# Causal attention: the product that normalises the probabilities on GpSimd, and a new order of the work around it

## The chip, the cores and the metric

One core of a Trainium2 chip runs the whole program in one launch. The metric is the device time of one execution in microseconds (us). The core has five engines with queues of their own: TensorE (PE, its weight loads PEld), VectorE (DVE), ScalarE (ACT), GpSimd (POOL) and SyncE (SP), which wait for each other by semaphores only.

## The reference

128 samples of 8192 numbers pass through a convolutional tokeniser with self-attention, then four residual layers, each on a layer norm of its input `h` of shape 128 samples x 128 tokens x 64: attention with L1-distance scores, a routed feed-forward layer, causal attention, and a mixture of eight experts. The change touches only the causal attention (`_L1_attn_ref`), with `b` = 128 samples, `t` = 128 tokens, `e` = 64 and `h` = 8 heads:

```
q = (x @ Wq + bq).reshape(b, t, h, e)
k = (x @ Wk + bk).reshape(b, t, h, e)
v = (x @ Wv + bv).reshape(b, t, h, e)
scores = jnp.einsum('bihe,bjhe->bhij', q, k) / jnp.sqrt(jnp.asarray(e, jnp.float32))
scores = jnp.where(j >= i, -jnp.inf, scores)
scores = jnp.where(i == 0, 0.0, scores)
att = jax.nn.softmax(scores, axis=-1)
att = jnp.where(i == 0, 0.0, att)
out = jnp.einsum('bhij,bjhe->bihe', att, v).reshape(b, t, h * e)
return out @ Wu + bu
```

Query token 0 sees nothing, so its row of `att` is zero; `later` is the column that is 0 for token 0 and 1 elsewhere. Everything is float32.

## The kernel before

`h` stays in SBUF for the whole program. `causal_attention` goes through the samples in 32 groups of four (`CG`), one sample per step; step b (0 to 3) of group n has the sample number t = 4n + b. Each engine runs its own list of steps, written out for the first and last groups and as a loop over two groups between them (`run`). There is no planner: the order on each engine is the order of the `if` blocks in its `step`, and `wait_ge` holds a queue until a semaphore has reached a count. All matrix results lie in the eight PSUM banks `PS`.

In step t TensorE does, in this order: the scores of sample t + 2 into banks 2 and 3 (L1615); the eight transposes of the probabilities of sample t into banks 4 and 5 (L1623); a quarter of the q and k projection of a later group into banks 0 and 1 (L1638); in step 1 the transposes of the normed input (L1646), in step 2 the output projection of the group before (L1655), in step 3 its transposes back (L1662); the values of sample t, that is probabilities times v, into bank 6 (L1671); and at the end of steps 1 and 3 the v projection of two samples, also into banks 0 and 1 (L1682). Banks 0 and 1 thus carry q and k in each step and v between steps 1 and 2 and between 3 and 0: the next user waits until the copy out is done (`qk_kept`, `v_kept`).

VectorE in step t: the reciprocal of the eight row sums (L1507) once ScalarE's exponentials of sample t are done; the product of the 128x1024 probabilities with `later` and the reciprocals (L1509), for which TensorE's transposes wait; the copy of xT (step 2) or uT (step 3); the mask added to the scores of sample t + 2 (L1525); their row maxima (L1528); in steps 0 and 2 the copy of q and k with scale and bias (L1531); in step 3 the two additions into `h` (L1536, L1538); the start of a later group's layer norm in step 1 (L93 to L102) and its end in step 3 (L107, L1545). GpSimd does only the root of the norm, once per group (L112).

ScalarE in step t: the copy of the values of sample t - 1 out of bank 6 (`outT`, L1568); in steps 0 and 2 the copy of v for two samples (L1572); five of the eight exponentials of sample t + 1, each with its row sums (L1558; `EARLY`); the copy of the transposed probabilities (`prT`, L1581); in steps 1 and 3 the copy of q and k (L1585); the other three exponentials. `pr`, `sc`, `nmax` and `tot` have two buffers each, by the parity of the sample; `prT` has one.

## Time and profile before

| | us |
|---|---|
| median of three executions | 5727.82 (5720.6 to 5733.72) |
| the profiled execution, its own time | 5738.94 |
| its span in the profile | 5737.2 |
| mean granted clock of TensorE | 0.988 of full speed |
| busy over the span: PE, DVE, ACT, POOL | 5411.8, 5246.7, 5091.1, 172.9 |
| the causal attention: first scores to the last addition into `h` | 4670.5 to 5445.4 |

A row of a timeline gives the start in us from the start of the span, the duration, the engine, the line and what is written from what; in square brackets stands how long the engine had been idle before and what released it. Durations of one engine may overlap a little, since the next instruction starts while the last results of the one before are on their way; so the time an instruction takes of its engine is read from its start to the next one's start. "Idle before" in the groups by line is the sum of such idle time.

### The profile page before, as it was taken

What the parts mean: (1) busy time and instruction counts of PE and PEld (TensorE: products, weight loads), DVE (VectorE), ACT (ScalarE), POOL (GpSimd) and SP (SyncE); (2) the same over time, 40 slices, a digit from 0 to 9 for tenths busy, and PEclk for the clock granted to TensorE, in tenths of its full rate; (3) what the DMA queues carried; (4) which work ended last, traced back from release to release, by engine and by line L of the source; (5) the groups of instructions that cost most, each with busy time, mean ns of one, the idle gap of its engine ahead of it and who ended that gap; (6) DMA issues with size and microseconds to landing.
All of it is one profiled execution on the core that took longest, in us unless ns stands there. A gap on an engine that the chain in (4) does not pass through costs nothing. (4 is left out here: it accounts for less than half of the span.)

```text
span 5737.2 us, 133488 instructions
## 1 busy us (share of the span) xinstructions
PE 5411.8 (94%) x50198; PEld 2232.2 (39%) x50198; DVE 5246.7 (91%) x8804; ACT 5091.1 (89%) x7326; POOL 172.9 (3%) x173
## 2 busy tenths in 40 slices
PE   7979999999999999999999999999999879999878
PEld 3433333333333333333333333333333556666533
DVE  5879999999999999999999999999999769999786
ACT  2579999999999999999999999999999659999844
POOL 1100000000000000000000000000000210000020
PEclk9989999999999999999999999999999989999989
DMA  7912222222222222222222222222222100000000
GB/s 139 150 49 72 74 69 67 66 77 67 68 69 70 76 68 66 67 76 68 69 69 69 77 66 68 68 77 68 69 69 69 62 1 0 0 0 0 1 12 19
DMA packets 402341, 342.67 MB, mean 60 GB/s; under 512 B 64722, under 2 KB 373970, under 8 KB 383954
## 3 DMA queue, kind: packets, MB, share of 16 engines
q1 hardware_dynamic: 401362, 332.86, 22.9%
q8 instruction: 410, 6.72, 0.5%
q10 hardware_dynamic: 384, 1.57, 0.2%
q14 instruction: 185, 1.52, 0.1%
HBM read 181.14 MB, written 153.11 MB: 58 GB/s over the span
## 5 line engine op out<-in xcount | busy, mean ns | idle before, releaser
L1278 ACT ACTIVATE arena<-l_qs,l1w_nxh 128x1024 f32<-128x1024 f32 x3712 | 3897.8, 1140 | 99.5 <-PE banks L1298 96.1
L1298 PE MATMUL banks<-arena,l1w_window 128*32 128x512 f32 x32768 | 3599.5, 594 | 62.0 <-DVE arena L1234 31.3
L1234 DVE TENSOR_SCALAR arena<-l_qs,l1w_xT 128x1024 f32<-128x1024 f32 x4480 | 3084.0, 745 | 84.3 <-PE banks L1298 84.2
L1298 PEld LDWEIGHTS banks<-arena,l1w_window 128*32 128x32 f32 x32768 | 1023.2, 110 | 2493.0 <-issue 2190.1
L1558 ACT ACTIVATE ca_pr<-ca_sc,ca_nmax 128x128 f32<-128x128 f32 x1024 | 397.6, 399 | 4.7 <-DVE ca_nmax L1528 4.7
L1142 DVE SCALAR_TENSOR_TENSOR banks<-banks,l_xterm,l_terms 128x128 f32<-128x128 f32 x768 | 222.4, 350 | 0.0
L1160 DVE TENSOR_TENSOR l1w_a<-l1w_a,l_den 128x512 f32<-128x512 f32 x256 | 175.4, 685 | 44.3 <-issue 44.3
L1558 ACT ACTIVATION_READ_ACCUMULATOR ca_pr<-ca_sc,ca_nmax 128x1 f32 x1024 | 203.5, 199 | 0.0
L1623 PE MATMUL banks<-arena,ca_pr 128*128 128x128 f32 x1024 | 140.7, 280 | 60.8 <-DVE ca_pr L1509 60.7
L1166 DVE STREAM_TRANSPOSE l_aT<-l1w_a 128x512 f32<-128x512 f32 x256 | 180.2, 704 | 0.1
L1149 DVE TENSOR_REDUCE l_den<-l1w_a 128x4 f32<-128x516 f32 x256 | 174.9, 683 | 4.1 <-ACT l1w_a L1253 4.1
L1509 DVE SCALAR_TENSOR_TENSOR ca_pr<-ca_pr,arena,ca_tot 128x1024 f32<-128x1024 f32 x128 | 164.5, 1285 | 4.5
L1253 ACT ACTIVATE l1w_a<-banks 128x512 f32<-128x512 f32 x256 | 148.8, 581 | 18.2 <-DVE banks L1142 18.2
L1528 DVE TENSOR_REDUCE ca_nmax<-ca_sc 128x8 f32<-128x1024 f32 x128 | 156.2, 1220 | 4.4
L1525 DVE TENSOR_TENSOR ca_sc<-banks,arena 128x1024 f32<-128x1024 f32 x128 | 155.9, 1218 | 3.4 <-PE banks L1615 2.6
L1671 PE MATMUL banks<-ca_prT,ca_v 128*64 128x128 f32 x2048 | 138.5, 277 | 20.8 <-ACT ca_prT L1581 20.7
L1638 PE MATMUL banks<-ca_xT,arena 64*128 64x256 f32 x1024 | 149.8, 412 | 7.1 <-DVE ca_k L1531 3.8
L112 POOL TENSOR_TENSOR rt_ln_rstd<-rt_ln_var,rt_ln_minus_half 128x8 f32<-128x8 f32 x16 | 26.4, 1653 | 4213.6 <-DVE rt_ln_var L102 4213.6
L1133 DVE TENSOR_TENSOR l_v<-banks,l1w_bv 128x1024 f32<-128x1024 f32 x128 | 152.2, 1189 | 0.0
L1615 PEld LDWEIGHTS banks<-ca_k,ca_q 64*128 64x128 f32 x2048 | 131.7, 190 | 42.0 <-issue 41.6
L1615 PE MATMUL banks<-ca_k,ca_q 64*128 64x128 f32 x2048 | 144.3, 281 | 0.8 <-issue 0.8
L1623 PEld LDWEIGHTS banks<-arena,ca_pr 128*128 128x128 f32 x1024 | 110.4, 141 | 83.9 <-DVE ca_pr L1509 80.3
(268 smaller groups left out, 4369.7 us busy)
## 6 DMA issues: line engine op xcount, KB each, us to landing
l_bounce<-l1w_a SPq DMA_DIRECT2D x1024, 64.0 KB, 2.1
l_eT<-l_bounce SPq DMA_DIRECT2D x256, 256.0 KB, 3.2
l_by_query<-l_aT SPq DMA_DIRECT2D x1024, 64.0 KB, 2.5
l_aS<-l_by_query SPq DMA_DIRECT2D x64, 1024.0 KB, 4.9
arena<-tok_bounce SPq DMA_DIRECT2D x96, 128.0 KB, 7.3
l1w_xT<-l_x SPq DMA_DIRECT2D x128, 64.0 KB, 4.0
arena<-in_x_rows_dram SPq DMA_DIRECT2D x56, 128.0 KB, 4.7
tok_bounce<-tok_h SPq DMA_DIRECT2D x16, 257.0 KB, 3.8
```

The source lines that it names most:

```text
L1142: nc.vector.scalar_tensor_tensor(out=logits, in0=logits, scalar=xterm[:, bank, c:c + 1], in1=terms[:, c // 2], op0=ALU.subtract, op1=ALU.add)\
L1149: nc.vector.tensor_reduce(den[:, slot, :], a[:, slot, :, 0:T + 1], AX.X, ALU.add).then_inc(s.total, 1)
L1160: nc.vector.tensor_tensor(e, e, spread(den[:, slot, :], 2, T), ALU.mult).then_inc(s.norm, 1)
L1166: nc.vector.transpose(aT[:, slot].rearrange("p a (c k) -> p c a k", c=QUADS), a[:, slot, :, 0:T].rearrange("p c (a r) -> p c a r", r=32)). ...
L1234: nc.vector.tensor_scalar(tiles[:, m, c, :], qs[:, j, :], xT[:, j, 0, key:key + 1], 0.0, ALU.subtract, ALU.max).then_inc(s.tile_vector, 1)
L1278: nc.scalar.activation(tiles[:, m, c, :], qs[:, j, :], ACT.Abs, scale=0.5, bias=nxh[:, j, key:key + 1]).then_inc(s.tile_scalar, 1)
L1298: mm = nc.tensor.matmul(PS[32 * c:32 * c + 32, bank % 2, :], window[:, hh, BANK_QUADS - 1 - kq:BANK_QUADS - 1 - kq + 32], tiles[:, m, :, h ...
L1509: nc.vector.scalar_tensor_tensor(out=pr[:, e], in0=pr[:, e], scalar=later[:, 0:1], in1=spread(tot[:, e], 2, TOK), op0=ALU.mult, op1=ALU.mult)\
L1528: nc.vector.tensor_reduce(nmax[:, e], sc[:, e], AX.X, ALU.max, negate=True).then_inc(s.nmax, 1)
L1558: last = nc.scalar.activation(pr[:, e, c, :], sc[:, e, c, :], ACT.Exp, bias=nmax[:, e, c:c + 1], accum_out=tot[:, e, c:c + 1])
L1615: mm = nc.tensor.matmul(PS[:, 2 + a, hp * TOK:(hp + 1) * TOK], q[rows, kslot, hp, kb % 2, kb // 2, :], k[rows, kslot, hp, kb % 2, kb // 2, ...
L1623: mm = nc.tensor.transpose(PS[:, 4 + c // 4, (c % 4) * TOK:(c % 4 + 1) * TOK], pr[:, b % 2, c, :], ident[:])
```

## The change

- GpSimd now multiplies the probabilities of sample t with the reciprocals, in place, and VectorE only makes the reciprocals and multiplies those, 128x8, with `later` (new semaphore `inverse`).
- `pr` has four buffers instead of two. ScalarE's exponentials of sample t + 1 wait for transposes of sample t - 3 instead of t - 1.
- TensorE does the transposes of the probabilities after the other work of the step, and the values of sample t - 1 just before them. Only the v projection still follows, in steps 1 and 3.
- ScalarE copies `prT` of sample t - 1 at the start of step t, then `outT` of sample t - 2.
- The copy of v out of PSUM moves from ScalarE to VectorE, in steps 0 and 2 behind the reciprocals.
- VectorE copies q and k in steps 1 and 2 (ScalarE in 0 and 3), and does so ahead of the row maxima; `EARLY` is 3.
- The start of the layer norm is cut in two: sum and centring at the end of step 0, squares and variance at the end of step 1. GpSimd's root comes in step 2 behind its product.

```diff
 def layer_norm_start(dve, nc, n, src, b, s):
+    layer_norm_centre(dve, nc, n, src, b, s)
+    layer_norm_variance(dve, nc, n, b, s)
...
-        pr = p.sb("pr", [P, 2, HEADS, TOK])
+        pr = p.sb("pr", [P, CG, HEADS, TOK])
...
-        QK_ON_VECTOR = (0, 2)
-        EARLY = 5
+        QK_ON_VECTOR = (1, 2)
+        EARLY = 3
...
-                with pool.Fori(0, CGROUPS) as g:
-                    layer_norm_root(pool, nc, g, ln, s)
+
+                def step(n, slot, b):
+                    t = CG * n + b
+                    if there(t):
+                        e = b % 2
+                        pool.wait_ge(s.inverse, t + 1)
+                        nc.gpsimd.tensor_tensor(pr[:, b], pr[:, b], spread(tot[:, e], 2, TOK), ALU.mult).then_inc(s.norm, 1)
+                    if there(CG * (n + 3)) and b == 2:
+                        layer_norm_root(pool, nc, n + 3, ln, s)
+
+                run(pool, step)
...
                         dve.wait_ge(s.recip, t + 1)
-                        nc.vector.scalar_tensor_tensor(out=pr[:, e], in0=pr[:, e], scalar=later[:, 0:1],
-                                                       in1=spread(tot[:, e], 2, TOK), op0=ALU.mult, op1=ALU.mult)\
-                            .then_inc(s.norm, 1)
+                        nc.vector.tensor_scalar(tot[:, e], tot[:, e], later[:, 0:1], None, ALU.mult).then_inc(s.inverse, 1)
+                    if there(CG * n) and b % 2 == 0:
+                        dve.wait_ge(s.v_psum, 2 * n + b // 2 + 1)
+                        nc.vector.tensor_copy(v[:, slot, b:b + 2, :], PS[:, 0:2, :]).then_inc(v_kept[b // 2], 1)
...
-                        dve.wait_ge(s.masked, t + 3)
-                        nc.vector.tensor_reduce(nmax[:, e], sc[:, e], AX.X, ALU.max, negate=True).then_inc(s.nmax, 1)
                     if there(t + QK_AHEAD) and b in QK_ON_VECTOR:
                         for (dst, src, col), scale in zip(keep_qk(dve, n, slot, b), (D ** -0.5, 1.0)):
                             nc.vector.tensor_scalar(dst, src, scale, col, ALU.mult, ALU.add).then_inc(qk_kept[b], 1)
+                    if there(t + 2):
+                        e = b % 2
+                        dve.wait_ge(s.masked, t + 3)
+                        nc.vector.tensor_reduce(nmax[:, e], sc[:, e], AX.X, ALU.max, negate=True).then_inc(s.nmax, 1)
...
+                    if there(CG * (n + 3)) and b == 0:
+                        layer_norm_centre(dve, nc, n + 3, h[:, bass.ds(CG * (n + 3), CG), :], ln, s)
                     if there(CG * (n + 3)) and b == 1:
-                        layer_norm_start(dve, nc, n + 3, h[:, bass.ds(CG * (n + 3), CG), :], ln, s)
+                        layer_norm_variance(dve, nc, n + 3, ln, s)
...
                     if there(t - 1):
-                        oslot, ob = (slot, b - 1) if b else (1 - slot, CG - 1)
-                        act.wait_ge(s.o_psum, t)
-                        act.wait_ge(s.uT_psum, count(n - 1 if b else n - 2))
+                        act.wait_ge(s.prT_psum, t)
+                        act.wait_ge(s.o_psum, count(t - 1))
+                        nc.scalar.activation(prT[:], PS[:, 4:6, :].rearrange("p a (h t) -> p (a h) t", t=TOK),
+                                             ACT.Copy).then_inc(s.prT, 1)
+                    if there(t - 2):
+                        oslot, ob = (slot, b - 2) if b > 1 else (1 - slot, b + 2)
+                        act.wait_ge(s.o_psum, t - 1)
+                        act.wait_ge(s.uT_psum, count(n - 1 if b > 1 else n - 2))
                         nc.scalar.activation(outT[:, oslot, :, ob, :], PS[:, 6, :].rearrange("p (a t) -> p a t", t=TOK),
                                              ACT.Copy).then_inc(s.outT, 1)
-                    if there(CG * n) and b % 2 == 0:
-                        act.wait_ge(s.v_psum, 2 * n + b // 2 + 1)
-                        nc.scalar.activation(v[:, slot, b:b + 2, :], PS[:, 0:2, :], ACT.Copy).then_inc(v_kept[b // 2], 1)
                     if there(t + 1):
                         act.wait_ge(s.nmax, t + 2)
-                        act.wait_ge(s.prT_psum, count(t))
+                        act.wait_ge(s.prT_psum, count(t - 2))
                         act.wait_ge(s.norm, count(t))
                         exponentials(t, b, range(0, EARLY))
-                    if there(t):
-                        act.wait_ge(s.prT_psum, t + 1)
-                        act.wait_ge(s.o_psum, t)
-                        nc.scalar.activation(prT[:], PS[:, 4:6, :].rearrange("p a (h t) -> p (a h) t", t=TOK),
-                                             ACT.Copy).then_inc(s.prT, 1)
...
-                    if there(t):
-                        pe.wait_ge(s.norm, t + 1)
-                        pe.wait_ge(s.prT, t)
-                        for c in range(HEADS):
-                            mm = nc.tensor.transpose(PS[:, 4 + c // 4, (c % 4) * TOK:(c % 4 + 1) * TOK], pr[:, b % 2, c, :],
-                                                     ident[:])
-                        mm.then_inc(s.prT_psum, 1)
...
-                    if there(t):
-                        pe.wait_ge(s.prT, t + 1)
-                        if b % 2 == 0:
-                            pe.wait_ge(v_kept[b // 2], n + 1)
-                        pe.wait_ge(s.outT, t)
+                    if there(t - 1):
+                        vslot, vb = (slot, b - 1) if b else (1 - slot, CG - 1)
+                        pe.wait_ge(s.prT, t)
+                        if vb % 2 == 0:
+                            pe.wait_ge(v_kept[vb // 2], n + 1)
+                        pe.wait_ge(s.outT, count(t - 1))
...
+                    if there(t):
+                        pe.wait_ge(s.norm, t + 1)
+                        pe.wait_ge(s.prT, t)
+                        for c in range(HEADS):
+                            mm = nc.tensor.transpose(PS[:, 4 + c // 4, (c % 4) * TOK:(c % 4 + 1) * TOK], pr[:, b, c, :],
+                                                     ident[:])
+                        mm.then_inc(s.prT_psum, 1)
```

The waits of the q and k projection are as before: in steps 0 and 2 it waits for the copy of v that the last v projection filled banks 0 and 1 with, in steps 1 and 3 for the q and k copy of the step before.

## Rows read from the trace of the kernel before

**Rows 1.** Stretches: length; busy (instructions) of PE, PEld, DVE, ACT, POOL; granted clock.
```profile
5000.00:5100.00 100.00, 89.90 (x896) 64.49 (x892) 92.79 (x132) 94.14 (x331) 5.03 (x5) 1.00 0.00 0
```

**Rows 2.** Groups by line, 4400 to 5400 us: busy, mean ns, idle before, releaser.
```profile
L1623 PE MATMUL banks<-arena,ca_pr 128*128 128x128 f32 x968 | 132.2, 279 | 56.9 <-DVE ca_pr L1509 56.9
```

**Rows 3.** The timeline, all engines: start us, duration us, engine, line, operation.
```profile
5005.00 1.94 PE L1655 MATMUL banks<-ca_outT,arena 128*64 128x512 f32 x8
...
5006.77 1.04 PE L1671 MATMUL banks<-ca_prT,ca_v 128*64 128x128 f32 x16
...
5007.74 1.16 PE L1615 MATMUL banks<-ca_k,ca_q 64*128 64x128 f32 x16
...
5008.83 1.09 PE L1623 MATMUL banks<-arena,ca_pr 128*128 128x128 f32 x8
...
5009.86 1.13 PE L1638 MATMUL banks<-ca_xT,arena 64*128 64x256 f32 x8
...
5010.92 0.66 PE L1662 MATMUL banks<-arena,ca_uT 128*128 128x128 f32 x4
...
5011.51 1.09 PE L1671 MATMUL banks<-ca_prT,ca_v 128*64 128x128 f32 x16
...
5011.75 0.68 ACT L1585 ACTIVATE ca_k<-banks,arena 128x512 f32<-128x512 f32 x1
...
5012.32 0.40 ACT L1558 ACTIVATE ca_pr<-ca_sc,ca_nmax 128x128 f32<-128x128 f32 x1
...
5012.53 1.13 PE L1682 MATMUL banks<-arena,ca_xT 64*128 64x512 f32 x4
...
5013.47 0.59 ACT L1568 ACTIVATE ca_outT<-banks 128x512 f32<-128x512 f32 x1
5013.49 1.06 PE L1615 MATMUL banks<-ca_k,ca_q 64*128 64x128 f32 x16
...
5013.61 0.20 DVE L1507 RECIPROCAL ca_tot<-ca_tot 128x8 f32<-128x8 f32 x1 [0.34 <-ACT ca_pr L1558]
5013.85 1.28 DVE L1509 SCALAR_TENSOR_TENSOR ca_pr<-ca_pr,arena,ca_tot 128x1024 f32<-128x1024 f32 x1
5013.95 1.02 ACT L1572 ACTIVATE ca_v<-banks 128x1024 f32<-128x1024 f32 x1
5014.85 0.41 ACT L1558 ACTIVATE ca_pr<-ca_sc,ca_nmax 128x128 f32<-128x128 f32 x1
5015.05 1.22 DVE L1525 TENSOR_TENSOR ca_sc<-banks,arena 128x1024 f32<-128x1024 f32 x1
...
5015.19 1.09 PE L1623 MATMUL banks<-arena,ca_pr 128*128 128x128 f32 x8 [0.64 <-DVE ca_pr L1509]
...
5017.44 0.74 DVE L1531 TENSOR_SCALAR ca_q<-banks,arena 128x512 f32<-128x512 f32 x1
```

**Rows 4.** The timeline: GpSimd's work, once per group, and the norm's variance.
```profile
5001.00 1.01 POOL L112 TENSOR_TENSOR ca_ln_rstd<-ca_ln_var,ca_ln_minus_half 128x4 f32<-128x4 f32 x1 [22.86 <-DVE ca_ln_var L102]
...
5023.72 0.42 DVE L98 TENSOR_TENSOR ca_ln_sq<-ca_ln_xc 128x256 f32<-128x256 f32 x1
...
5024.63 0.17 DVE L102 TENSOR_SCALAR ca_ln_var<-ca_ln_var 128x4 f32<-128x4 f32 x1
...
5024.88 1.01 POOL L112 TENSOR_TENSOR ca_ln_rstd<-ca_ln_var,ca_ln_minus_half 128x4 f32<-128x4 f32 x1 [22.87 <-DVE ca_ln_var L102]
```

**Rows 5.** The timeline in the experts stage: a 128x1024 GpSimd product beside VectorE.
```profile
5513.44 2.37 POOL L1791 TENSOR_TENSOR h<-h,ex_ln_xn 128x1024 f32 x1 [14.20 <-DVE ex_ln_xn L107]
5513.49 1.28 DVE L1886 TENSOR_TENSOR ex_scaled_hid<-ex_hid,banks 128x512 f32<-128x512 f32 x2 [0.25 <-ACT ex_hid L1917]
```

**Rows 6.** One line's instructions: count, duration min/median/max in ns, first and last start.
```profile
L1886 DVE TENSOR_TENSOR ex_scaled_hid<-ex_hid,banks x128: 678/680/690, 5483.8 to 5725.5; 128x512 f32<-128x512 f32 x128
```

**Rows 7.** The same view of the GpSimd copies in the routed stage.
```profile
L884 POOL COPY arena<-rtw_wr x64: 396/399/871, 4487.0 to 4622.9; 128x258 f32 x64
```

**Rows 8.** The timeline beside four of these copies.
```profile
4505.94 0.89 DVE L107 TENSOR_TENSOR rt_ln_xn<-rt_ln_xc,rt_ln_rstd 128x512 f32<-128x512 f32 x1
```

More of the change, by code:

```diff
@@ L91, in layer_norm_start, with layer_norm_centre @@
 def layer_norm_start(dve, nc, n, src, b, s):
+    layer_norm_centre(dve, nc, n, src, b, s)
+    layer_norm_variance(dve, nc, n, b, s)
+def layer_norm_centre(dve, nc, n, src, b, s):
     nc.vector.tensor_reduce(b.sum[:], src, AX.X, ALU.add).then_inc(s.ln_sum, 1)
@@ L96, in layer_norm_start, with layer_norm_variance @@
                                    op0=ALU.mult, op1=ALU.add).then_inc(s.ln_centred, 1)
+def layer_norm_variance(dve, nc, n, b, s):
     dve.wait_ge(s.ln_centred, n + 1)
@@ L1437, in causal_attention @@
         s = p.sems(LN_SEMS + "warm scaled bvT_psum bvT const_psum bu_row bias biased x_psum xT qk_psum v_psum scores "
-                   "masked nmax exp recip norm prT_psum prT o_psum outT uT_psum uT u_psum half_added added")
+                   "masked nmax exp recip inverse norm prT_psum prT o_psum outT uT_psum uT u_psum half_added added")
         qk_kept = [p.sem(f"qk_kept{b}") for b in range(CG)]
@@ L1557, in exponentials @@
                     for c in heads:
-                        last = nc.scalar.activation(pr[:, e, c, :], sc[:, e, c, :], ACT.Exp, bias=nmax[:, e, c:c + 1],
+                        last = nc.scalar.activation(pr[:, (b + 1) % CG, c, :], sc[:, e, c, :], ACT.Exp, bias=nmax[:, e, c:c + 1],
                                                     accum_out=tot[:, e, c:c + 1])
@@ L1671, in step @@
                             mm = nc.tensor.matmul(PS[64 * a:64 * a + 64, 6, hp * TOK:(hp + 1) * TOK],
-                                                  v[:, slot, b, c * D:(c + 1) * D], prT[:, HEAD_ORDER.index(c), :],
+                                                  v[:, vslot, vb, c * D:(c + 1) * D], prT[:, HEAD_ORDER.index(c), :],
                                                   start=True, stop=True)
                         mm.then_inc(s.o_psum, 1)
+                    if there(t):
[5 more added lines that the diff above has]
+                        mm.then_inc(s.prT_psum, 1)
                     if b % 2 and there(CG * (n if b == 1 else n + 1)):
```

## The prediction

> **What bounds the kernel now.** I read the stretches first, then the groups by line, then the timeline of one group of four samples. Only the causal attention changes, and it repeats itself: GpSimd's root, once per group, starts at 5001.00 and at 5024.88 [rows 4], so a group takes 23.88 us, and 32 groups make up the stage. In that stage the stretch view has PE at 89.9%, DVE at 92.8% and ACT at 94.1% busy, POOL at 5%, with the full clock granted [rows 1]. No engine is the bound alone; each waits for another in turn, so a sum of busy time doesn't decide and the chain has to be walked. What the reader sees in the groups by line: TensorE's transposes (L1623) stood idle 56.9 us in all, every bit of it for the product L1509 [rows 2], that is about 1.9 us per group. In the timeline the reciprocals start 0.14 after ScalarE has gone on to its next instruction (13.47 to 13.61), the product 0.24 later, it takes 1.28, and the transposes start 0.06 behind it, after 0.64 of idle TensorE [rows 3].
>
> **What each thing takes of its engine**, from start to next start [rows 3]. TensorE: scores 1.09, transposes 1.03, q and k projection 1.06, values 1.02, v projection 0.96, output projection 1.77, its transposes back 0.59; the two transposes of the normed input I put at 0.3 (two of the eight that take 1.03, with their start). Per group 4 x 4.20 + 2 x 0.96 + 1.77 + 0.59 + 0.3 = 21.4. ScalarE: `outT` 0.48, a 128x1024 copy 0.90 (that is `v`, and `prT` has the same shape), half a q and k copy 0.57, an exponential with its sums 0.385 (three between 12.32 and 13.47). A finished group of matmuls ends 0.06 past the next one's start; with 0.05 of handoff I put 0.1 to 0.11 between TensorE and whoever waits.
>
> **The change part by part.**
>
> The product. VectorE loses 1.28 less 0.08 of overlap, 1.2 per sample, 4.8 per group. The trace has a GpSimd product of the same size, 128x1024, at 2.37 [rows 5]. One operand is now a broadcast of eight numbers, which no row shows; the bounds are 1.6 (the one-input copies at 399 ns for 258 columns [rows 7], times four) and 5.2 (2.37 times 871/399, the longest of these copies over the usual one). I take 2.37, the row of the same shape and kind. The chain from the reciprocals to the transposes was 1.58 (13.61 to 15.19 [rows 3]). It becomes 0.24, plus 0.17 for the 128x8 product, as L102, plus 0.08 for GpSimd's start behind it (24.80 to 24.88 [rows 4]), plus 2.37, plus 0.1, in sum 3.0. That is 1.4 longer, and whether it costs is a matter of what TensorE does meanwhile. As for VectorE itself beside it: two DVE products with one operand in PSUM and one in SBUF start 0.05 behind the GpSimd product and take 1.28 together [rows 5], and that line's longest is 690 ns with a median of 680 [rows 6]. So I charge nothing for the mask addition and the copies from PSUM that now run beside GpSimd.
>
> Against that stands a rule. A DVE norm product with both operands in SBUF beside the copies took 0.89 [rows 8], and the copies themselves reach 871 ns with a median of 399 [rows 7]. The Trainium skill (SBUF — State Buffer, "Who interferes with whom") says that a DVE instruction with two SBUF inputs and a GpSimd instruction that reads SBUF shut each other out for the whole instruction. The trace agrees that something is held up. By the rule each meeting would cost up to 2.37; by the walk below there is none, since the norm's two-operand instructions come at the end of VectorE's steps 0, 1 and 3, over 3.5 us behind the reciprocals, and the product is over after 2.9.
>
> The v copy. ScalarE loses 2 x 0.90, VectorE gains 2 x 1.2 (the mask addition takes 1.22 for the same 1024 columns from PSUM [rows 3]; ScalarE's 1.02 is the lower bound, and the added mask operand can only have made the row longer). VectorE's sum per group falls by 4.8 - 2.4 - 4 x 0.1 = 2.0. But banks 0 and 1 are needed by the q and k projection, which in steps 0 and 2 now follows the scores directly; the transposes that used to lie between are gone to the end. The v projection ends 0.17 into the scores (12.53 + 1.13 against 13.49), so even a VectorE at rest would hold TensorE until 0.17 + 0.05 + 1.22 + 0.06 = 1.50, where the scores take 1.07: 0.43 of new idle time, twice per group. Behind this waiting projection stand the values and the transposes, and behind those ScalarE's `prT`.
>
> The other edits. Four `pr` buffers take away a wait for transposes that would otherwise bite with them at the end of the step; the norm in two halves and the maxima behind the q and k copy only reorder VectorE. I cost these at nothing as long as VectorE is ahead; in the clock of the walk below it is free at 10.5 for the reciprocals of 11.84, and at 28.4 for those of 29.2. GpSimd's root now waits in step 2 behind a product: that is over at 19.7, the root at 20.8, and VectorE wants it at the end of step 3, about 27.5. No DMA is issued or moved in this stage.
>
> **The walk through one group.** Zero is the start of TensorE's scores in step 3. That is a good place to start, because step 2 is long on TensorE (with the 1.77) and short on ScalarE, which has been idle and starts step 3 by the transposes.
> 1. ScalarE starts `prT` at 0.11; 0.90 + 0.48 + 8 x 0.385 + 1.14 = 5.60, so it is free at 5.71. TensorE in step 3: 1.09 + 1.06 + 0.59 + 1.02 + 1.03 + 0.96 = 5.75, scores of step 0 start there.
> 2. Reciprocals of sample 0 at 5.85, copy of v at 6.20 (0.24 and 0.1 for the two small ones), done and seen at 7.48. The projection should have begun at 6.82: 0.66 idle.
> 3. The projection is seen by ScalarE at 7.48 + 1.06 + 0.1 = 8.64; its q and k copy in step 0 would have been ready at 5.71 + 0.90 + 0.48 + 1.15 = 8.24. Then 1.14 and five exponentials, 1.92: 11.70.
> 4. Reciprocals of sample 1 at 11.84, product, transposes at 14.84. TensorE was at 10.6 at the end of step 0 and would have been there at about 14.1: 0.17 of idle for `outT` and 0.55 for the product.
> 5. Transposes and v projection, 1.99: scores of step 2 at 16.83. VectorE is free at 16.8 (0.34 + 1.14 + 1.32 + 1.13 and 1.08 for the norm's variance from 23.72 to 24.80 [rows 4]), copies v at 17.17, done and seen at 18.45: 0.54 idle.
> 6. Projection 1.06, output projection 1.77, values 1.02, transposes 1.03: 23.33, the next step 3.
>
> In the other two places the product is early enough: sample 0's is there at 8.85, wanted at 9.6; sample 2's at 19.8, wanted at 22.3; sample 3's starts a microsecond ahead of step 3. So a group takes 23.33, of it 21.4 work of TensorE and 1.93 idle (0.66, 0.17, 0.55, 0.54), against 23.88 with 2.5 idle. Most of what the moved transposes gain is given back at the v copy and at sample 1's product.
>
> **The sum.** 0.55 x 31 periods is 17 us. The ends cost: first and last sample have a chain 1.4 longer with nothing beside it, together some 2 us. Net 15. Against the profiled execution: 5738.94 - 15 = 5724. That execution lies 11 above the median shown, so the predicted time is 5727.8 - 15 = 5713, a gain of 0.26%. About 0.2% (11.5 us, thus 5716.4) is what a measurement can tell from no change.
>
> **The rivals.**
>
> *The product is hidden at sample 1 too.* If GpSimd doesn't read the broadcast operand anew for each element, the product comes near the copies' 1.6. From 1.83 down the 0.55 of step 1 is gone, no more: 5713 - 17 = 5696. For it speaks that nothing in the trace has such an operand; against it, that the only rows of two inputs stand at 2.37. The Trainium skill (GPSIMD Engine Reference, "3.1 Elementwise — side-by-side cycle accounting") puts a two-input product at about 2.6 cycles per element for the shared read port; by it one gets an estimate of 2.2 us and more for 1024, so it doesn't speak for this rival.
>
> *Slower: product and mask addition hold each other up.* Place: steps 0 and 1, where the mask addition or the copy of v starts within GpSimd's 2.37. Price: the product longer by one of these, 1.22: at sample 1 all of it, at sample 0 1.22 less the 0.7 it has to spare, 1.7 per group, less the 0.55 gained, 1.2 x 31 = 36 and 2 for the ends: 5766. It decides from a product of 2.9 on, where the gain is gone. For it: the copies that doubled [rows 7]. Against: the pair that didn't [rows 5, 6]. If the norm's halves should meet a product after all, it is the same rival at a similar price.
>
> *No change.* VectorE comes later than walked: two waits of small instructions per step, each a roundtrip, and the v copy behind them. From 0.35 per group the gain is under the limit; at 0.5, 5725. For it: three engines above 90% before, and a step 1 on VectorE that ends in the very moment it is needed. Against: VectorE's 2.0 per group less.
>
> **How the numbers follow.** The forecast 0.50, its own range 5704 to 5723 (0.35 to 0.85 per group), the larger part, 0.36, over the limit of faster. Hidden product 0.16, slower by the hold-up 0.20, no change 0.14 (0.12 within the limit, 0.02 above). Faster 0.36 + 0.16 = 0.52, same 0.14 + 0.12 = 0.26, slower 0.22. The range reaches down to 5692, just past the hidden product, and up to 5742, into the nearer part of the hold-up; some 0.05 lie below, 0.15 above.
>
> **What would show it.** GpSimd's root every 23.3 us; its product at 2.35 to 2.4 in every step; the q and k projection idle 0.5 to 0.7 in steps 0 and 2 with the v copy as releaser; transposes idle only in step 1, released by GpSimd, 0.5 long; L1525 still 1.22. Wrong: a product of 2.9 or more, or under 1.8; idle at the transposes in three of four steps; a period outside 23.0 to 23.6.

## The result, and the profile after

The changed kernel takes 5722.1 us (median of 20 runs, 5715.8 to 5728.3), the kernel before on the same chips 5733.0 (20 runs, 5720.6 to 5741.0). The ratio is 0.9982, 95% interval 0.9976 to 0.9988: faster by 10.8 us or 0.18%, which is just inside the 0.2% that I had set as what one can tell. Forecast was a gain of 15 us, 0.26%. The interval of the gain, 7 to 14 us, leaves that out by a little. Of the 9 us between the forecast 5713 and 5722, 4 are this shortfall; the other 5 are the kernel before, whose median over 20 runs lies that much above the three I had. The time came near by luck: two terms of the sum were wrong, and they missed in opposite directions.

The profiled execution spans 5719.8 us, 17.4 less than the one before. Only about half of that is the change's: the causal attention stage began at 4637.19 instead of 4644.90 though nothing ahead of it differs, and from GpSimd's first instruction of the stage to its first of the next the stage takes 794.4 us instead of 803.3. The table divides it at the reciprocals of the 128 samples (their starts, read from both timelines):

| us | before | after | difference |
|---|---|---|---|
| start of the stage to sample 16 | 129.94 | 129.92 | 0.0 |
| samples 16 to 112 | 573.06 | 569.50 | -3.6 |
| per group of four in that part | 23.88 | 23.73 | -0.15 |
| samples 112 to 127 | 87.65 | 80.52 | -7.1 |
| last reciprocals to the next stage | 12.69 | 14.46 | +1.8 |
| the stage | 803.3 | 794.4 | -8.9 |

I had forecast 0.55 per group, 17 us in all, and 2 us lost at the ends. It is 0.15 per group, and the two ends together gained 5.3. All of the 7.1 of samples 112 to 127 lies behind sample 121: from its reciprocals to those of sample 127 it takes 27.4 us instead of 34.5.

The stretch view of the changed kernel, over the same 100 us as [rows 1] (the columns are those of that row):

```profile
5000.00:5100.00 100.00, 89.15 (x910) 65.06 (x906) 83.77 (x141) 86.64 (x324) 34.36 (x21) 1.00 0.00 0
```

VectorE and ScalarE are relieved, from 92.8% to 83.8% and from 94.1% to 86.6%. TensorE is about as busy as before, 89.2% for 89.9%. The granted clock is full.

The groups by line, 4400 to 5400 us as in [rows 2] (busy, mean ns, idle before, releaser):

```profile
L1498 POOL TENSOR_TENSOR ca_pr<-ca_pr,ca_tot 128x1024 f32<-128x1024 f32 x124 | 235.3, 1898 | 472.7 <-DVE ca_tot L1525 472.7
...
L1649 PE MATMUL banks<-ca_xT,arena 64*128 64x256 f32 x1024 | 143.7, 400 | 76.4 <-DVE ca_xT L1532 42.6 <-DVE ca_v L1528 29.2 <-ACT ca_k L1603 2.9
...
L1691 PE MATMUL banks<-arena,ca_pr 128*128 128x128 f32 x984 | 134.5, 279 | 0.5 <-POOL ca_pr L1498 0.5
L1683 PE MATMUL banks<-ca_prT,ca_v 128*64 128x128 f32 x1952 | 132.0, 277 | 12.7 <-ACT ca_outT L1594 11.9 <-ACT ca_prT L1588 0.8
```

The transposes (now L1691) have gone from 56.9 us of idle time to 0.5. More than all of it has come back one block higher, at the projection (L1649): 76.4, in two parts, behind VectorE's copy of v and behind its copy of xT. The larger part is xT's, and it was not in my walk. From 4780 to 5340 us, where both kernels run their full pattern, the idle times of all TensorE lines add up to 55.4 us before and 64.7 us after, 2.36 and 2.74 per group of four. So TensorE waits more than before, and it is its work per group that has fallen, by 0.5: in steps 1 and 3 scores and projection take 1.00 and 0.96, with no transposes between them. The product takes 1898 ns, not 2370.

The timeline from one step 3 to the next, as [rows 3] (start us, duration us):

```profile
5022.23 1.16 PE L1633 MATMUL banks<-ca_k,ca_q 64*128 64x128 f32 x16
...
5027.78 1.06 PE L1633 MATMUL banks<-ca_k,ca_q 64*128 64x128 f32 x16
...
5027.95 1.02 ACT L1588 ACTIVATE ca_prT<-banks 128x1024 f32<-128x1024 f32 x1
...
5028.33 0.23 DVE L1525 TENSOR_SCALAR ca_tot<-ca_tot,arena 128x8 f32<-128x8 f32 x1
5028.47 1.22 DVE L1528 COPY ca_v<-banks 128x1024 f32<-128x1024 f32 x1
5028.64 1.90 POOL L1498 TENSOR_TENSOR ca_pr<-ca_pr,ca_tot 128x1024 f32<-128x1024 f32 x1 [5.08 <-DVE ca_tot L1525]
...
5029.83 1.14 PE L1649 MATMUL banks<-ca_xT,arena 64*128 64x256 f32 x8 [0.99 <-DVE ca_v L1528]
...
5031.01 0.69 ACT L1603 ACTIVATE ca_q<-banks,arena 128x512 f32<-128x512 f32 x1 [0.40 <-PE banks L1649]
...
5034.77 1.90 POOL L1498 TENSOR_TENSOR ca_pr<-ca_pr,ca_tot 128x1024 f32<-128x1024 f32 x1 [4.23 <-DVE ca_tot L1525]
...
5035.72 1.09 PE L1683 MATMUL banks<-ca_prT,ca_v 128*64 128x128 f32 x16 [0.38 <-ACT ca_outT L1594]
...
5036.74 1.09 PE L1691 MATMUL banks<-arena,ca_pr 128*128 128x128 f32 x8
...
5038.73 1.06 PE L1633 MATMUL banks<-ca_k,ca_q 64*128 64x128 f32 x16
...
5039.11 0.17 DVE L109 TENSOR_SCALAR ca_ln_var<-ca_ln_var 128x4 f32<-128x4 f32 x1
5039.19 0.20 DVE L1523 RECIPROCAL ca_tot<-ca_tot 128x8 f32<-128x8 f32 x1
...
5039.56 1.22 DVE L1528 COPY ca_v<-banks 128x1024 f32<-128x1024 f32 x1
...
5040.69 0.42 DVE L1532 COPY ca_xT<-banks 128x256 f32<-128x256 f32 x1
...
5041.17 1.13 PE L1649 MATMUL banks<-ca_xT,arena 64*128 64x256 f32 x8 [1.38 <-DVE ca_xT L1532]
...
5045.99 1.16 PE L1633 MATMUL banks<-ca_k,ca_q 64*128 64x128 f32 x16
```

On the clock of the walk, zero at 5022.23: ScalarE is free at 5.72 (walk 5.71); the projection of step 0 starts at 7.60 (7.48) with the copy of v as releaser; the copies of q and k at 8.78 (8.64); sample 1's product at 12.54, over at 14.44, and the transposes at 14.51 (14.84) without a wait; the scores of step 2 at 16.50 (16.83); but the projection of step 2 starts only at 18.94 (18.45), with 1.38 of idle time, released by xT. What follows is as walked, and the next step 3 is at 23.76 (23.33).

### The profile page after: what moved, and what is told of

The parts are those of the page before. It is cut to its first block and busy times, and to the rows that moved or that the text cites. A ratio compares the mean times of both kernels' runs of the same rounds, so it can differ in the third digit from the quotient of the medians.

```text
span 5719.8 us, 133684 instructions
## 1 busy us (share of the span) xinstructions
PE 5382.3 (94%) x50178; PEld 2223.6 (39%) x50198; DVE 5172.9 (90%) x8868; ACT 5026.6 (88%) x7262; POOL 414.4 (7%) x301
## 5 line engine op out<-in xcount | busy, mean ns | idle before, releaser
L1498 POOL TENSOR_TENSOR ca_pr<-ca_pr,ca_tot 128x1024 f32<-128x1024 f32 x128 | 242.9, 1898 | 483.6 <-DVE ca_tot L1525 483.6
L1649 PE MATMUL banks<-ca_xT,arena 64*128 64x256 f32 x1024 | 143.7, 400 | 76.4 <-DVE ca_xT L1532 42.6
L1588 ACT ACTIVATE ca_prT<-banks 128x1024 f32<-128x1024 f32 x128 | 130.0, 1016 | 90.5 <-PE banks L1691 90.5
L1140 DVE TENSOR_TENSOR l_v<-banks,l1w_bv 128x1024 f32<-128x1024 f32 x128 | 152.5, 1191 | 0.0
L1691 PE MATMUL banks<-arena,ca_pr 128*128 128x128 f32 x1024 | 139.9, 279 | 0.5 <-POOL ca_pr L1498 0.5
```

Source lines behind the costliest of these rows:

```text
L1498: nc.gpsimd.tensor_tensor(pr[:, b], pr[:, b], spread(tot[:, e], 2, TOK), ALU.mult).then_inc(s.norm, 1)
```

## The experiments

Four theories were at stake for the lost 0.4 per group: VectorE's lateness in step 2, xT, the product's latency, and ScalarE. Each kernel's period is read from the reciprocals of samples 16 to 112, as in the table above; it is a mean over 24 groups of one profiled execution, which in the changed kernel are 23.68 to 23.77 long.

### The variance of the norm in step 0

```diff
-                    if there(CG * (n + 3)) and b == 1:
+                    if there(CG * (n + 3)) and b == 0:
                         layer_norm_variance(dve, nc, n + 3, ln, s)
```

> The changed kernel with the norm's squares and variance moved from the end of VectorE's step 1 to the end of step 0. Theory A (my walk, mended by the trace of the changed kernel): in step 2 TensorE's q and k projection waits for VectorE, which is late because step 1 ends with the variance (reciprocals 0.46 us behind the end of the exponentials). Step 0 has 1.28 us idle on VectorE, enough for 1.05. So the period of a group falls from 23.73 to 23.2, some 15 us in all, ratio to the kernel before about 0.9955. Rival B (ScalarE or TensorE sets step 2 anyway): the period stays within 0.1 of 23.73, ratio 0.998.

Period 23.22; 5709.8 us, ratio 0.9960 (0.9946 to 0.9974). Step 2 in its timeline:

```profile
5009.81 0.20 DVE L1523 RECIPROCAL ca_tot<-ca_tot 128x8 f32<-128x8 f32 x1 [0.40 <-ACT ca_pr L1579]
5009.85 1.06 PE L1633 MATMUL banks<-ca_k,ca_q 64*128 64x128 f32 x16
...
5010.19 1.22 DVE L1528 COPY ca_v<-banks 128x1024 f32<-128x1024 f32 x1
...
5011.32 0.41 DVE L1532 COPY ca_xT<-banks 128x256 f32<-128x256 f32 x1
...
5011.79 1.13 PE L1649 MATMUL banks<-ca_xT,arena 64*128 64x256 f32 x8 [0.88 <-DVE ca_xT L1532]
```

The reciprocals now wait for the exponentials instead of the other way round, v is copied 0.34 after the scores have started (0.83 in the changed kernel: 5038.73 to 5039.56), and the projection's idle time is 0.88 instead of 1.38. Theory A holds: 23.22 for the 23.2 expected. It also shows xT: the copy of v is over at 5011.41, and TensorE waits until xT is over at 5011.73.

### The copy of v ahead of the reciprocals, and both

```diff
+                    if there(CG * n) and b % 2 == 0:
+                        dve.wait_ge(s.v_psum, 2 * n + b // 2 + 1)
+                        nc.vector.tensor_copy(v[:, slot, b:b + 2, :], PS[:, 0:2, :]).then_inc(v_kept[b // 2], 1)
                     if there(t):
                         e = b % 2
                         dve.wait_ge(s.exp, t + 1)
...
-                    if there(CG * n) and b % 2 == 0:
-                        dve.wait_ge(s.v_psum, 2 * n + b // 2 + 1)
-                        nc.vector.tensor_copy(v[:, slot, b:b + 2, :], PS[:, 0:2, :]).then_inc(v_kept[b // 2], 1)
```

> The changed kernel with VectorE's copy of v ahead of the reciprocals in steps 0 and 2 instead of behind them. Theory A (the idle time of the projection hangs on when the copy of v starts; the reciprocals behind it have slack): projection of step 0 about 0.55 us earlier, period 23.2, ratio about 0.9955; TensorE's transposes of step 0 then wait about 0.3 for GpSimd. Rival B (the reciprocals and the product behind them are what is late): the later reciprocals cost as much as the copy gains, period 23.7 or more, ratio 0.998 or above.

Period 23.30; 5714.6 us, ratio 0.9968 (0.9956 to 0.9980). A gain again, near what theory A had. Its trace shows where: the projection of step 0 waits 0.43 us instead of 0.99, and that of step 2 still waits 1.40, released by xT.

> Both of these edits on the changed kernel: variance in step 0, copy of v ahead of the reciprocals. Theory A: the two gains are in different places and add to about 0.8 of a group's 23.73 us: period 22.9, ratio about 0.993. Rival B (one bound behind both, ScalarE's steps 3 and 0): no more than the better one of the two alone, period 23.2.

Period 23.12; 5706.1 us, ratio 0.9957 (0.9943 to 0.9971). Here theory A missed: the two do not add, the pair is only 0.1 better than the better one alone. Rival B's number nearly came (no more than the better one, 23.2), but not for its reason, ScalarE: the rows show a wait for xT. Step 2 in its timeline:

```profile
5004.81 1.06 PE L1633 MATMUL banks<-ca_k,ca_q 64*128 64x128 f32 x16
...
5005.03 1.22 DVE L1522 COPY ca_v<-banks 128x1024 f32<-128x1024 f32 x1 [0.63 <-PE banks L1701]
...
5006.17 0.19 DVE L1526 RECIPROCAL ca_tot<-ca_tot 128x8 f32<-128x8 f32 x1
...
5006.40 0.23 DVE L1528 TENSOR_SCALAR ca_tot<-ca_tot,arena 128x8 f32<-128x8 f32 x1
5006.53 0.42 DVE L1532 COPY ca_xT<-banks 128x256 f32<-128x256 f32 x1
...
5007.01 1.13 PE L1649 MATMUL banks<-ca_xT,arena 64*128 64x256 f32 x8 [1.14 <-DVE ca_xT L1532]
```

VectorE is now early (0.63 of idle time before the copy of v), but xT stands behind the two small instructions, so the projection starts at 7.01 though v is out at 6.25. Most of what the earlier copy wins in step 2 is lost to xT. This is the wait that I had missed, by itself.

### xT on ScalarE

Both edits, and in step 2:

```diff
-                        dve.wait_ge(s.x_psum, n + 3)
-                        dve.wait_ge(s.v_psum, count(2 * (n + 1)))
-                        nc.vector.tensor_copy(xT[:, slot].rearrange("p a t -> p (a t)"), PS[:, 7, 0:CG // 2 * TOK])\
-                            .then_inc(s.xT, 1)
...
+                    if there(CG * (n + 2)) and b == 2:
+                        act.wait_ge(s.x_psum, n + 3)
+                        act.wait_ge(s.v_psum, count(2 * (n + 1)))
+                        nc.scalar.activation(xT[:, slot].rearrange("p a t -> p (a t)"), PS[:, 7, 0:CG // 2 * TOK],
+                                             ACT.Copy).then_inc(s.xT, 1)
```

> The changed kernel with the norm's variance in step 0, VectorE's copy of v ahead of the reciprocals, and the copy of xT in step 2 on ScalarE, behind its copy of prT. Theory A: of the idle time of the projection in step 2, the part beyond the copy of v itself is the copy of xT, which stands behind v and two small instructions on VectorE; in the trace of the kernel with the first two edits the projection starts at 5007.01, the copy of v is over at 5006.25. ScalarE has 3 us of idle time ahead of step 3. So the period falls by 0.7 from 23.12 to 22.4, the ratio to about 0.992. Rival B (ScalarE's 0.3 to 0.4 more in step 2 delays the exponentials of sample 3 and with them step 3): 23.1 or more.

Period 22.51; 5685.7 us (5674.1 to 5688.7), ratio 0.9914 (0.9901 to 0.9928).

```profile
4999.59 1.04 ACT L1583 ACTIVATE ca_prT<-banks 128x1024 f32<-128x1024 f32 x1
4999.91 1.06 PE L1633 MATMUL banks<-ca_k,ca_q 64*128 64x128 f32 x16
...
5000.13 1.23 DVE L1522 COPY ca_v<-banks 128x1024 f32<-128x1024 f32 x1 [0.63 <-PE banks L1701]
5000.49 0.40 ACT L1588 ACTIVATE ca_xT<-banks 128x256 f32<-128x256 f32 x1
...
5001.27 0.19 DVE L1526 RECIPROCAL ca_tot<-ca_tot 128x8 f32<-128x8 f32 x1
...
5001.50 1.13 PE L1649 MATMUL banks<-ca_xT,arena 64*128 64x256 f32 x8 [0.53 <-DVE ca_v L1522]
...
5006.43 1.02 ACT L1583 ACTIVATE ca_prT<-banks 128x1024 f32<-128x1024 f32 x1 [1.98 <-PE banks L1691]
```

The projection starts 0.14 after the end of the copy of v and has waited 0.53, for the copy of v alone. ScalarE did the 0.40 in time that it had idle: it still waits 1.98 for step 3. In the pair, 0.62 lay between 6.39 (the end of v and the same 0.14) and 7.01; taken away, it brings 0.61 per group. This version beats both kernels, by 46 us or 0.9% against before.

### The product back on VectorE

```diff
-                        nc.vector.tensor_scalar(tot[:, e], tot[:, e], later[:, 0:1], None, ALU.mult).then_inc(s.inverse, 1)
+                        nc.vector.scalar_tensor_tensor(out=pr[:, b], in0=pr[:, b], scalar=later[:, 0:1],
+                                                       in1=spread(tot[:, e], 2, TOK), op0=ALU.mult, op1=ALU.mult)\
+                            .then_inc(s.norm, 1)
```

> The changed kernel with the product back on VectorE, as one instruction with the column of zeros and ones; all the rest of the change stays, and GpSimd does only the root. Theory A (VectorE's lateness at the copies of v is what costs): each step of VectorE is 1.06 us longer, the period grows by 2 us or more to about 26, ratio about 1.010 to 1.013. Rival B (the product's latency counts, which is about 1 us shorter here): the period stays near 23.9, ratio 1.000.

Period 29.0; 5881.8 us, ratio 1.0263 (1.0249 to 1.0277): theory A in kind, but twice the size. Two stretches of it (the columns as in [rows 1]):

```profile
5000.00:5029.00 29.00, 22.01 (x232) 16.04 (x228) 26.14 (x38) 22.54 (x87) 2.01 (x2) 1.00 0.00 0
5029.00:5060.00 31.00, 25.64 (x214) 17.77 (x214) 24.20 (x34) 20.50 (x78) 1.01 (x1) 0.83 0.00 0
```

The projection of step 2 in the first and in the second stretch:

```profile
5003.90 1.14 PE L1647 MATMUL banks<-ca_xT,arena 64*128 64x256 f32 x8 [2.98 <-DVE ca_xT L1530]
...
5030.73 2.08 PE L1647 MATMUL banks<-ca_xT,arena 64*128 64x256 f32 x8 [2.98 <-DVE ca_xT L1530]
```

The groups that ran at the full clock take 26.9 us, near the forecast 26. But the projection of step 2 has 2.98 us of idle TensorE in one piece here, and in about three groups of four the granted clock falls for a while (to 0.83 over the second stretch), and the same matrix products take 2.08 instead of 1.14; those groups take 28.5 to 30.8. The mean is 29.0. So by this reading 3.2 of the 5.3 us per group are VectorE's work, and the rest is the clock. Without the product on GpSimd the rest of the change makes the kernel slower.

### Only the product on GpSimd

The kernel before with GpSimd's product as in the change, on `pr[:, e]`, with VectorE's 128x8 product ahead of it and the norm's root behind it in step 2; all else is as it was.

> The kernel before with only the product moved to GpSimd (and the root of the norm behind it in step 2); the order of TensorE, the two buffers, v and the copies of q and k stay as they were. Theory A (in the old order the product's latency stands bare before the transposes): the chain from the reciprocals to the transposes is 2.5 us instead of 1.58, in four places per group, of which three were waiting already: the period grows from 23.88 by 2.5 to 3.5 us, ratio about 1.016. Rival B (VectorE's 4 us less per group pays for it): period at or below 23.9, ratio 1.000 or less.

Period 26.51; 5817.8 us, ratio 1.0154 (1.0138 to 1.0169). In its groups by line:

```profile
L1630 PE MATMUL banks<-arena,ca_pr 128*128 128x128 f32 x1024 | 139.9, 279 | 155.9 <-POOL ca_pr L1491 152.5
```

Theory A: the transposes wait 152.5 us for GpSimd. Neither half of the change is worth anything without the other: the product alone costs 2.6 per group, the rest without it 5.2 (3.0 at the full clock), together they gain 0.15.

### The copy of v back on ScalarE

```diff
-                    if there(CG * n) and b % 2 == 0:
-                        dve.wait_ge(s.v_psum, 2 * n + b // 2 + 1)
-                        nc.vector.tensor_copy(v[:, slot, b:b + 2, :], PS[:, 0:2, :]).then_inc(v_kept[b // 2], 1)
...
+                    if there(CG * n) and b % 2 == 0:
+                        act.wait_ge(s.v_psum, 2 * n + b // 2 + 1)
+                        nc.scalar.activation(v[:, slot, b:b + 2, :], PS[:, 0:2, :], ACT.Copy).then_inc(v_kept[b // 2], 1)
```

> The changed kernel with the copy of v back on ScalarE, in steps 0 and 2 behind prT and outT. Theory A: the projection waits for a copy that now starts 1.4 us into ScalarE's step, 0.5 us later in step 0 and, with ScalarE's step 0 longer by 0.9, about 0.7 later in step 2: period 24.4, ratio about 1.002. Rival B (VectorE is what is late, and is relieved by 1.1 us twice per group): period 23.3, ratio 0.996.

Period 24.32; 5741.0 us, ratio 1.0019 (1.0010 to 1.0029). Theory A. In its timeline the projection of step 0 starts 2.63 after the scores (5005.65 to 5008.28), in the changed kernel 2.05 (5027.78 to 5029.83). So in this kernel the copy does belong on VectorE, by 0.6 per group.

### A dense second operand for the product

```diff
-                        nc.gpsimd.tensor_tensor(pr[:, b], pr[:, b], spread(tot[:, e], 2, TOK), ALU.mult).then_inc(s.norm, 1)
+                        nc.gpsimd.tensor_tensor(pr[:, b], pr[:, b], wqk.rearrange("p a (h t) -> p (a h) t", t=TOK), ALU.mult).then_inc(s.norm, 1)
```

> The changed kernel with GpSimd's second operand taken from 1024 different columns of a weight tile instead of the eight reciprocals, so the probabilities are not normalised; everything else is the same. Theory A (a broadcast operand is cheaper to read): the product takes 2.36 us instead of 1.90, and since the projection of step 2 waits for VectorE and not for the transposes, the period stays within 0.1 of 23.73. Rival B (the length does not come from the operand): 1.90 as before. Rival C (the product has no slack in step 1): the period grows by 0.4 to 24.1.

The instructions of the line (count, duration min/median/max in ns), in the experiment and then in the changed kernel:

```profile
L1498 POOL TENSOR_TENSOR ca_pr<-ca_pr,arena x128: 2352/2362/2375, 4671.9 to 5415.8; 128x1024 f32<-128x1024 f32 x128
```

```profile
L1498 POOL TENSOR_TENSOR ca_pr<-ca_pr,ca_tot x128: 1896/1897/1900, 4674.5 to 5417.7; 128x1024 f32<-128x1024 f32 x128
```

The broadcast operand is what makes 1.90 of 2.36. And the period is 23.72 in this one execution, as with 1.90: the 0.46 that I had mis-sized would have cost nothing here. Over the 4400 to 5400 us of the groups by line the transposes now wait 11.6 us for GpSimd (0.5 in the changed kernel), and the projection waits 11.1 less in all, 65.3 instead of 76.4 (of that for xT 29.9 instead of 42.6).

### Two probability buffers

```diff
-        pr = p.sb("pr", [P, CG, HEADS, TOK])
+        pr = p.sb("pr", [P, 2, HEADS, TOK])
...
-                        act.wait_ge(s.prT_psum, count(t - 2))
+                        act.wait_ge(s.prT_psum, count(t))
```

with the indices to match.

> The changed kernel with pr back at two buffers, so that the exponentials of sample t + 1 wait for the transposes of sample t - 1. Theory A (drawn from the trace after): ScalarE's copy of prT of sample t - 1 has waited for the same transposes ahead of the exponentials, so the four buffers hide nothing: period 23.73, ratio 0.998. Rival B (my prediction's reason for them): the wait bites, period 24 or more, ratio above 1.000.

Period 23.72; 5721.5 us, ratio 0.9984 (0.9974 to 0.9993), the same as the changed kernel. The four buffers do nothing for the time.

### The copies of q and k in steps 0 and 2 again

```diff
-        QK_ON_VECTOR = (1, 2)
+        QK_ON_VECTOR = (0, 2)
```

> The changed kernel with VectorE's copies of q and k back in steps 0 and 2 and ScalarE's in 1 and 3. Theory A (VectorE's full step 1 makes it late for step 2, and step 0 has 1.28 us idle for the 1.32 of these copies): the same relief as moving the variance, period 23.2 to 23.3, ratio 0.996. Rival B (ScalarE's step 1 becomes longer by 1.14, and its exponentials of sample 2 are then what VectorE waits for): period 23.7 to 24.3, ratio 0.998 to 1.002.

Period 23.35; 5711.0 us, ratio 0.9967 (0.9954 to 0.9979). Theory A, if 0.1 short. This part of the change costs 0.38 per group: it fills VectorE's step 1, the one in front of the late copy. My walk has these copies in their new places, but the forecast gives the move no price.

### The centring of the norm beside the product

The sum and the centring of step 0 moved from the end of VectorE's step to directly behind the reciprocals.

> The changed kernel with the norm's sum and centring of step 0 directly behind the reciprocals, so that the centring (two operands in SBUF) starts some 0.3 us into GpSimd's product. Theory A (the two shut each other out): the centring takes about 2.0 us instead of 0.43, the copy of v comes 2.4 later, the period is about 26. Rival B (no such effect at 0.43 us): centring 0.43, copy of v 0.8 later, period 24.5.

One execution: period 27.0, with a granted clock of 0.95 in 5000 to 5100 us. The timeline, and the line's durations:

```profile
5017.34 1.90 POOL L1498 TENSOR_TENSOR ca_pr<-ca_pr,ca_tot 128x1024 f32<-128x1024 f32 x1 [5.08 <-DVE ca_tot L1525]
...
5017.62 1.89 DVE L100 SCALAR_TENSOR_TENSOR ca_ln_xc<-ca_ln_sum,h 128x256 f32<-128x256 f32 x1
...
5020.80 1.14 PE L1649 MATMUL banks<-ca_xT,arena 64*128 64x256 f32 x8 [3.26 <-DVE ca_v L1530]
```

```profile
L100 DVE SCALAR_TENSOR_TENSOR ca_ln_xc<-ca_ln_sum,h x32: 424/1888/1903, 4635.0 to 5423.2; 128x256 f32<-128x256 f32 x32
```

The centring starts 0.28 into the product and ends 0.27 behind its end: 1.89 us for 0.43 of work. The product is not longer, 1.90. Theory A in the mechanism and nearly in the centring's length; the period is 1 us over it, part of which is the lower clock (0.93 to 0.95) of a TensorE that now idles 3.26 in one piece.

## Why the prediction came near, and which steps failed

The step that failed is the projection of step 2 (5 below); with it went the gain per group, 0.15 instead of 0.55. By the steps of the walk:

1. *ScalarE's step 3, the v projection*: right, 5.72 for 5.71. TensorE was 0.2 earlier (5.55 for 5.75), because the scores take 1.00 and the projection 0.96 when they follow each other directly, where I had taken 1.09 and 1.06 from rows in which the transposes stood next to them. The waits behind swallowed that.
2. *The copy of v and the projection of step 0*: right in place and releaser. TensorE waits longer, 0.90 to 0.99 for 0.66, but 0.2 of that is what it gained ahead of it.
3. *ScalarE's wait for that projection*: right, 8.78 for 8.64.
4. *The product at sample 1*: failed in size. It takes 1.90, not 2.37, and is hidden; the wait for `outT` just ahead is 0.38 instead of 0.17. That is nearly the condition of my first rival (1.83), but its price, 0.55, did not come: in the changed kernel, the dense operand puts the 0.46 back at no cost. The rival named the place and forgot that VectorE was due at the same instant. My own walk says so: VectorE is free for step 2 at 16.8 by its own chain, so TensorE would only have waited longer behind it.
5. *The projection of step 2*: failed, and this is the step that made the term wrong. I let it wait for the copy of v only. It belongs to a later group and also needs xT, which VectorE copies in the same step behind v and which is over 0.33 after v. The code has this wait in both kernels, and what I wrote of the waits of the q and k projection ahead of the prediction leaves it out. In the old order the transposes stood between, and the projection waited for xT only once in the whole stage (1.9 us). Besides, VectorE's step 1 ends at 16.96, 0.16 later than I put it; 0.33 and 0.16 are the 0.49 between 18.45 and 18.94. Two runs show that both delays count, each with a larger piece taken away: xT on ScalarE (-0.61 against the pair of edits, where it also stood behind two small instructions) and the variance moved (-0.51).
6. *The rest of step 2*: right, 4.82 for 4.88.

The reason that I gave for the gain failed with it. I had TensorE's idle time fall from 2.5 to 1.93 per group at the same work of 21.4; it rose from 2.36 to 2.74, and the work fell by 0.5. On TensorE the 0.15 is thus less work and not less waiting. No run takes the shorter blocks away, so how much of the 0.15 is theirs stays open.

Of the edits that I cost at nothing, one was worth nothing for another reason than given: ScalarE's copy of prT has waited for the same transposes, so the buffers cover no wait (two buffers: the same time). Another edit, without a price in the forecast, was not nothing: q and k in step 1 cost 0.38. I wrote that step 1 on VectorE ends in the very moment it is needed, as an argument for the rival of no change; it was right there, and the forecast should have leaned to it. The period of 23.73 lies outside the 23.0 to 23.6 that I had named as what would prove the walk wrong. The 0.15 per group also lies outside the 0.35 to 0.85 of my own range; 5722 lies inside the 5704 to 5723 only because the ends gained, and because that range is too wide at its upper end: 0.35 per group less 2 us gives 5719.

*The ends*: failed in sign. I charged 2 us for the longer chain of the last sample; that is there, +1.8. What I did not see is that from sample 122 on there is no q and k projection left, since it is made six samples ahead, and there the changed kernel runs at another pace. Its products, from GpSimd's timeline:

```profile
5408.75 1.90 POOL L1498 TENSOR_TENSOR ca_pr<-ca_pr,ca_tot 128x1024 f32<-128x1024 f32 x1 [2.57 <-DVE ca_tot L1525]
5413.22 1.90 POOL L1498 TENSOR_TENSOR ca_pr<-ca_pr,ca_tot 128x1024 f32<-128x1024 f32 x1 [2.57 <-DVE ca_tot L1525]
5417.68 1.90 POOL L1498 TENSOR_TENSOR ca_pr<-ca_pr,ca_tot 128x1024 f32<-128x1024 f32 x1 [2.57 <-DVE ca_tot L1525]
```

One sample takes 4.47. That is ScalarE's step alone, `prT` 0.91, `outT` 0.47 and eight exponentials 3.09. The kernel before:

```profile
5423.89 1.29 DVE L1509 SCALAR_TENSOR_TENSOR ca_pr<-ca_pr,arena,ca_tot 128x1024 f32<-128x1024 f32 x1
...
5425.23 1.97 PE L1623 MATMUL banks<-arena,ca_pr 128*128 128x128 f32 x8
...
5429.68 1.28 DVE L1509 SCALAR_TENSOR_TENSOR ca_pr<-ca_pr,arena,ca_tot 128x1024 f32<-128x1024 f32 x1
```

It took 5.8 between these two products and 6.1 to the next, since each sample waited for the product and the transposes in turn. A part of the gain is not the order's: the transposes took 1.97 instead of 1.09 here, as the granted clock was 0.57 over 5424 to 5428 us, behind 2.01 us of idle TensorE. That is up to 0.9 of the 7.1. The new order is thus worth the most where the q and k projection is gone. This is read from the two traces; no experiment here took the last samples by themselves.

*The hold-up between product and VectorE*: the rival did not come about. The mask addition beside the product takes 1.22 as before, the copy of v 1.22, as the pair of rows had it [rows 5, 6]. The norm's halves meet no product in the changed kernel (the centring takes 0.42 to 0.43 in all 32 groups). That they would pay is now shown: 1.89 for 0.43. The rule of the Trainium skill that I set against the change (SBUF — State Buffer, "Who interferes with whom": a DVE instruction with two SBUF inputs and a GpSimd instruction that reads SBUF block each other for the whole instruction) holds in these numbers, and so does its other half, that one SBUF input outside the 2-port modes does not contend. "For the whole instruction" does not hold of the small root in the kernel before: it starts at 5001.00 and takes 1.01, the product L1509 with its SBUF operands starts 0.57 into it, and both take what they always take (L1509 1283 to 1289 ns in all 128). The place where I put the mask addition into that rival had nothing for it but the rows of doubled copies [rows 7], which lay beside instructions with two SBUF operands.

On the broadcast operand I had set the figure of the Trainium skill (GPSIMD Engine Reference, "3.1 Elementwise — side-by-side cycle accounting", some 2.6 cycles per element for two inputs, an estimate of 2.2 us and more) against my first rival. For the dense operand the trace agrees, 2.36; for the broadcast one the trace has 1.90, which lies below the estimate, and the measurement decides.

## What to carry to other kernels

When a transfer or a matrix product is moved directly behind another user of its buffer, list every semaphore it waits for again, also those that never showed in the trace: the block that used to stand between hid them all. Where three engines are near balance, walk a whole period and mark each place where two releasers come within half a microsecond; a saving at one of them is worth nothing until the other moves too, and a filler instruction belongs where its engine waits, not where it is late. Look at the last rounds of a pipeline by themselves, since other work is missing there and another engine sets the pace.

## What the runs showed of the hardware

- GpSimd's 128x1024 float32 product takes 2.36 us with a dense second operand and 1.90 with one of eight values per partition, each used for 128 elements.
- A VectorE instruction with two SBUF operands that starts 0.28 us into such a product lasts to 0.27 us behind its end, 1.89 instead of 0.43; the product does not grow. A mask addition with one SBUF and one PSUM operand, and a copy from PSUM, took 1.22 beside it, as without it.
- TensorE's granted clock was 1.00 from 4740 to 5340 us of the changed kernel, where its longest idle time is 1.4 us. In the two runs in which it idled 3.0 or 3.3 us in one piece in each group the clock fell again and again (mean over the whole run 0.974 and 0.980, a mix of its two levels, 2.4 and 1.2 GHz), though not behind each of these idle times, and the price of the product on VectorE was 5.3 us per group instead of 3.2.
- The blocks of scores and projection took 1.00 and 0.96 us of TensorE one behind the other, 1.09 and 1.06 with the transposes between them. The cause was not tried.
